# Last stage of a two-layer image kernel: reordered, with its sums made by adding DMAs in memory

### Which function is being tuned?

```python
qkv = conv1x1(W_qkv, x)                                   # x is x1 here
v_s_conv = depthwise3x3(v_s, W_dw)
attn = softmax(einsum('bhcn,bhdn->bhcd', q, k) * scale_s)
out_s = conv1x1(W_proj_s, einsum('bhcd,bhdn->bhcn', attn, v) + v_s_conv)
xf = rfft2(x)
spatial_weights = conv1x1(W_ff2, gelu(conv1x1(W_ff1, x)))
out_f = conv1x1(W_proj_f, irfft2(xf * rfft2(spatial_weights)))
gate_f = sigmoid(conv1x1(W_gsf, out_s) + b_gsf)
gate_s = sigmoid(conv1x1(W_gfs, out_f) + b_gfs)
return x + out_s * gate_s + out_f * gate_f
```

### What was edited?

`x1` goes straight from its copy in memory into the output, during the spectral stage, on SyncE's queue. Each gated branch is then added to the output by a DMA that GpSimd issues (`accum_op=ALU.add`): first the s branch, then, once that one has landed, the f branch. GpSimd's sums and the second load of `x1` are gone; the last chunk is summed in part on VectorE. The s branch has four buffers in place of two. In the last stage VectorE takes the two gate products ahead of the join and the taps; TensorE takes `columns_back` first, then `project_s`, `project_f`, `make_gate_f`; ScalarE's order follows. Around it, the last two chunks of v are made later, some orders at the end of the stage before the spectra change, and ScalarE's split of the x columns no longer waits for the s columns.

```diff
-        def base(t): return 20 + t % 2
+        def base(t): return (20, 21, 4, 5)[t % 4]
@@ SyncE
                 sp.dma_start(flat(x1_in(t)), x1_d[edge(t)]).then_inc(x1_loaded[t % 4], 16)
+                sp.dma_start(image_rows(out, edge(t)), x1_d[edge(t)]).then_inc(out_seeded[t % 4], 16)
-            skewed([(0, reload_x1), (3, store_y)])
+            all_moved(sp, out_seeded)
+            for s in base_stored:
+                sp.wait_ge(s, (STEPS // 4 - int(s is base_stored[3])) * 16)
@@ TensorE
             def ahead(t):
                 if t == STEPS - 3:
+                    make_v(30)
                     project_s(0)
                 if t == STEPS - 2:
                     make_gate_f(0)
+                    make_v(31)
                     project_s(1)
...
-            skewed([(1, after(2, project_s)), (0, columns_back), (1, after(1, make_gate_f)), (2, project_f)])
+            skewed([(0, columns_back), (0, project_third), (1, after(3, project_s)), (2, project_f), (1, after(1, make_gate_f))])
@@ ScalarE
-                done(act, cols_made, t)
+                done(act, cols_x_made, t)
...
-            skewed([(1, after(2, copy_out_s)), (0, copy_half), (0, gather_next_y), (0, copy_first_row), (1, after(1, finish_gate_f)),
+            skewed([(2, after(1, finish_gate_f)), (0, copy_half), (0, gather_next_y), (0, copy_first_row), (1, after(2, copy_out_s)),
                     (2, finish_gate_s), (0, make_late_seed)])
@@ VectorE
-                done(dve, y_done, t, 2)
+                moved(dve, base_stored, t, 4)
                 v.tensor_tensor(flat(base(t)), bank[:, s_bank(t), :], flat(gate_s(t)), ALU.mult).then_inc(weighted_s, 1)
...
-            skewed([(0, taps_ahead), (0, join_halves), (0, taps_on), (3, before_last(gate_out_f)),
-                    (3, before_last(gate_out_s)), (0, taps_end)])
+            skewed([(3, before_last(gate_out_s)), (3, before_last(gate_out_f)), (0, join_halves), (0, taps_ahead), (0, taps_on),
+                    (0, taps_end)])
@@ GpSimd
-            def add_x1(t):
+            def add_base(t):
                 done(pool, weighted_s, t)
-                moved(pool, x1_reloaded, t)
-                g.tensor_tensor(flat(base(t)), flat(base(t)), flat(x1_again(t)), ALU.add).then_inc(base_done, 1)
-            def finish(t):
-                done(pool, base_done, t)
-                done(pool, gated, t)
-                g.tensor_tensor(flat(y_out(t)), flat(y_out(t)), flat(base(t)), ALU.add).then_inc(y_done, 1)
-            skewed([(0, before_last(add_x1)), (0, before_last(finish))])
+                moved(pool, out_seeded, t)
+                g.dma_start(image_rows(out, edge(t)), flat(base(t)), accum_op=ALU.add).then_inc(base_stored[t % 4], 16)
+            def add_y(t):
+                if t < STEPS - 1:
+                    done(pool, gated, t)
+                    moved(pool, base_stored, t)
+                else:
+                    pool.wait_ge(last_y_done, 1)
+                    moved(pool, out_seeded, t)
+                g.dma_start(image_rows(out, edge(t)), flat(y_out(t)), accum_op=ALU.add).then_inc(y_stored[t % 4], 16)
+            skewed([(0, before_last(add_base)), (1, add_y)])
```

More of the change, by code:

```diff
@@ L306, in x1_in @@
         def x1_in(t): return 28 + t % 2
-        def x1_again(t): return 4 + t % 2
         def y_in(t): return 6 + t % 2
@@ L341, in turned_bank, with s_bank @@
         def turned_bank(t): return 2 if t < STEPS - 1 else 7
-        first_v, double_v = 3, 29
-        early_pairs, first_tap = 7, 10
+        first_v, early_pairs, first_tap = 3, 7, 10
         late_first, late_steps = 4, 25
         def v_at(t):
-            if t < double_v:
+            if t < STEPS - 3:
                 return (t - first_v,) if t >= first_v else ()
-            n = double_v - first_v + 2 * (t - double_v)
-            return n, n + 1
-        def s_bank(t): return (0, 7, 5)[t % 3]
+            return (26,) if t == STEPS - 3 else (27, 28) if t == STEPS - 2 else (29,)
+        def s_bank(t): return (0, 5, 7)[t % 3]
         def small_out():
@@ L443, in conv_seq_kernel @@
         s_made = stage("s_made")
-        cols_made = stage("cols_made")
+        cols_x_made, cols_made = stage("cols_x_made"), stage("cols_made")
         split_x = stage("split_x")
@@ L461, in conv_seq_kernel @@
         outf_done = stage("outf_done")
+        first_row_in = sem("first_row_in")
         first_row_made = sem("first_row_made")
@@ L471, in conv_seq_kernel @@
         weighted_s = stage("weighted_s")
-        base_done = stage("base_done")
         gated = stage("gated")
-        y_done = stage("y_done")
-        last_chain = sem("last_chain")
         last_y_done = sem("last_y_done")
@@ L505, in conv_seq_kernel @@
         x1_loaded = [sem(f"x1_loaded{i}") for i in range(4)]
-        x1_reloaded = [sem(f"x1_reloaded{i}") for i in range(2)]
+        out_seeded = [sem(f"out_seeded{i}") for i in range(4)]
+        base_stored = [sem(f"base_stored{i}") for i in range(4)]
         y_stored = [sem(f"y_stored{i}") for i in range(4)]
@@ L789, in make_s, with add_gram_early, add_gram_late @@
                 last.then_inc(s_made, 1)
-            skewed([(0, read_out), (1, turn_out), (2, project), (3, turn_x1), (4, make_ff1), (5, add_gram), (5, make_s)])
+            def add_gram_early(t):
+                if t < STEPS - 2:
+                    add_gram(t)
+            def add_gram_late(t):
+                if t >= STEPS - 2:
+                    add_gram(t)
+            skewed([(0, read_out), (1, turn_out), (2, project), (3, turn_x1), (4, make_ff1), (5, add_gram_early), (5, make_s),
+                    (5, add_gram_late)])
             def columns(t):
@@ L800, in columns @@
                 for k in range(4):
-                    mm(bank[:, 0, k * 128:(k + 1) * 128], plane_x[:, edge(t) * GROUP + k, :],
-                       square("col_fwd"), start=True, stop=True)
+                    last = mm(bank[:, 0, k * 128:(k + 1) * 128], plane_x[:, edge(t) * GROUP + k, :],
+                              square("col_fwd"), start=True, stop=True)
+                last.then_inc(cols_x_made, 1)
                 if t == 0:
@@ L871, in project_s @@
                     pe.wait_ge(small_dve, 13)
+                    pe.wait_ge(v_saved, 2)
+                    all_done(pe, split_x)
+                if t == 1:
+                    all_done(pe, products)
+                if t == 2:
                     all_done(pe, v_saved)
-                    all_done(pe, split_x)
-                if t == 2:
-                    all_done(pe, products)
                 done(pe, conv1, pair_of(t))
@@ L906, in columns_back @@
                 last.then_inc(outf_turned, 1)
-                if t == 0:
+                if t == 1:
+                    pe.wait_ge(first_row_in, 1)
                     mm(bank[:, 4, 0:128], ring[:, first_y, 0:128], square("col_inv_a"), start=True, stop=True
@@ L919, in project_f, with project_third @@
                 mm(bank[:, 6, :], weight("gate_fs"), flat(outf(t)), start=True, stop=True).then_inc(outf_made, 1)
-            skewed([(1, after(2, project_s)), (0, columns_back), (1, after(1, make_gate_f)), (2, project_f)])
+            def project_third(t):
+                if t == 1:
+                    project_s(2)
+            skewed([(0, columns_back), (0, project_third), (1, after(3, project_s)), (2, project_f), (1, after(1, make_gate_f))])
         @block.scalar
@@ L1028, in make_gelu, with gelu_last, gelu_on @@
                 op(flat(gelu(t)), bank[:, 5, :], ACT.Gelu).then_inc(gelu_done, 1)
-            skewed([(1, copy_out), (3, copy_x1_t), (5, before_last(keep_s)), (4, make_gelu), (2, round_x1)])
+            def gelu_last(t):
+                if t >= STEPS - 2:
+                    make_gelu(t)
+            def gelu_on(t):
+                if t < STEPS - 2:
+                    make_gelu(t)
+            skewed([(1, copy_out), (4, gelu_last), (3, copy_x1_t), (5, before_last(keep_s)), (4, gelu_on), (2, round_x1)])
             def exponents(t):
@@ L1088, in make_early_seed @@
                 for e in range(early_pairs):
-                    if t == max(chunks_for(e) + first_v, first_tap - 1 + 3 * e):
+                    if t == max(chunks_for(e) + first_v, first_tap - 2 + 3 * e):
                         make_seed_v(e)
@@ L1124, in ahead @@
                 if t == STEPS - 3:
+                    save_v(30)
                     copy_out_s(0)
@@ L1127, in ahead @@
                     finish_gate_f(0)
+                    save_v(31)
                     copy_out_s(1)
@@ L1165, in _ @@
             all_done(act, back_done)
-            op(ring[:, first_y, 0:128].rearrange("p (g c) -> p g c", c=GROUP), inverse[:, :, 0, :], ACT.Copy)
             gather_y(0)
-            skewed([(1, after(2, copy_out_s)), (0, copy_half), (0, gather_next_y), (0, copy_first_row), (1, after(1, finish_gate_f)),
```

(13 more changed lines are left out.)

### What did one profiled run look like?

One profiled execution on the slowest core, in us unless ns is written; L12 is line 12 of the kernel. 1 busy time (PEld: TensorE's weight loads), 2 busy tenths in 40 slices (PEclk: granted clock), 3 DMA queues, 4 the chain that ended last, 5 costly groups with the idle time before them and its releaser, 6 DMA issues.

```text
span 787.9 us, 15491 instructions; the slowest of 8 cores (782.9 to 787.9 us)
## 1 busy us (share of the span) xinstructions
PE 695.9 (88%) x4129; PEld 540.9 (69%) x4129; DVE 584.8 (74%) x952; ACT 457.3 (58%) x1099; POOL 308.2 (39%) x331
## 2 busy tenths in 40 slices
PE   1799999999779999997799899999878888888885
PEld 1789888898669989896688788887644444334442
DVE  4989999995167878776344999999347878778763
ACT  2366766675347666665478677777644444444442
POOL 4011010110015555555032566766315555555554
PEclk9899999999889999999999999999999999999999
DMA  7893333332545565551011111112102222222223
GB/s 192 220 263 99 99 94 95 104 95 70 146 121 161 171 174 163 175 169 51 27 54 42 42 54 42 54 47 63 41 15 80 79 66 72 80 81 80 82 80 121
DMA packets 56259, 78.04 MB, mean 99 GB/s; under 512 B 5096, under 2 KB 23280, under 8 KB 56176
## 3 DMA queue, kind: packets, MB, share of 16 engines
q1 hardware_dynamic: 51072, 68.11, 29.4%
q0 software_dynamic: 5104, 8.93, 4.6%
HBM read 51.86 MB, written 25.17 MB: 98 GB/s over the span
## 4 chain that ended last, share of the span: by engine, by line
PE 72%; DVE 12%; issue 8%; ACT 4%; DMA 2%; DVEq 1%; ACTq 0%; SPq 0%; POOL 0%; POOLq 0%
PE bank L823 7%; PE bank L676 5%; PE bank L878 4%; PE bank L678 4%; PE bank L698 4%; PE bank L711 4%; PE bank L734 4%; PE bank L904 4%; PE bank L705 4%; PE bank L831 3%; DVE ring L1451 3%; PE bank L879 3%; PE bank L810 3%; PE bank L801 3%; PE bank L787 3%
## 5 line engine op out<-in xcount | busy, mean ns | idle before, releaser
L1451 DVE SCALAR_TENSOR_TENSOR ring<-plane_a,taps,ring 128x1024 f32<-128x1024 f32 x112 | 162.3, 1450 | 9.8 <-ACT ring L1084 7.2
L1227 DVE SCALAR_TENSOR_TENSOR ring<-plane_a,taps,ring 128x1024 f32<-128x1024 f32 x105 | 132.7, 1277 | 6.6 <-PE bank L678 4.3
L1619 POOL TENSOR_TENSOR ring<-ring 128x512 f32<-128x512 f32 x31 | 60.5, 1950 | 103.2 <-DVE ring L1515 103.2
L1575 POOL TENSOR_TENSOR ring_r<-ring,ring_r 128x512 fp32r<-128x512 f32 x31 | 39.9, 1289 | 116.2 <-ACT ring_r L1005 116.2
L1554 POOL DMA_DIRECT2D ring_r<-in_patches x32 | 17.0, 536 | 151.2 <-PE bank L678 151.2
L823 PE MATMUL bank<-ring,squares 128*128 128x260 f32 x256 | 63.1, 390 | 6.0 <-DVE ring L1432 6.0
L823 PEld LDWEIGHTS bank<-ring,squares 128*128 128x128 f32 x256 | 48.4, 193 | 26.8 <-issue 20.3
L1120 ACT ACTIVATE ring<-bank,vectors 128x512 f32<-128x512 f32 x32 | 22.0, 687 | 66.0 <-DVE ring L1522 64.5
L878 PE MATMUL bank<-plane_a,mix 128*128 128x512 f32 x64 | 34.8, 625 | 27.9 <-DVE ring L1515 27.9
L676 PE MATMUL bank<-ring,plane_a 128*128 128x128 f32 x256 | 59.4, 316 | 0.0
L1605 POOL TENSOR_TENSOR ring<-ring 128x8 f32<-128x8 f32 x32 | 25.1, 786 | 87.5 <-DVE ring L1432 87.5
(11 more groups left out here) (189 smaller groups left out, 1915.1 us busy)
## 6 DMA issues: line engine op xcount, KB each, us to landing
ring<-x_scratch SPq DMA_DIRECT2D x64, 256.0 KB, 2.7
ring_r<-in_patches POOLq DMA_DIRECT2D x32, 256.0 KB, 3.0
q_scratch<-ring SPq DMA_DIRECT2D x32, 256.0 KB, 2.0
ring<-q_scratch SPq DMA_DIRECT2D x32, 256.0 KB, 3.2
ring<-in_x SPq DMA_DIRECT2D x32, 256.0 KB, 3.9
x_scratch<-ring SPq DMA_DIRECT2D x32, 256.0 KB, 2.4
out<-ring SPq DMA_DIRECT2D x32, 256.0 KB, 3.1
plane_a<-in_x SPq DMA_DIRECT2D x14, 512.0 KB, 10.5
```

The costliest lines, as they stand in the source:

```text
L1227: v.scalar_tensor_tensor(out=eight(parts(n)), in0=tap_rows(n, own[m]), scalar=taps0[:, own[m]:own[m] + 1], in1=eight(parts(n) if m else se ...
L1451: v.scalar_tensor_tensor(out=eight(convs_v(n)), in0=tap_rows(edge_pair(n), own[m]), scalar=taps1[:, own[m]:own[m] + 1], in1=eight(convs_v( ...
L1619: g.tensor_tensor(flat(base(t)), flat(base(t)), flat(x1_again(t)), ALU.add).then_inc(base_done, 1)
```

### How fast was the old version?

| what | value |
|---|---|
| time, median of 3 (lowest to highest) | 791.2 us (788.19 to 792.02) |
| the profiled execution, its time and span | 789.51 us, 787.9 us |
| busy share of the span: PE, DVE, ACT, POOL | 88%, 74%, 58%, 39% |
| 660 to 720 us (last stage): PE, DVE, ACT, POOL busy | 49.97, 46.09, 27.91, 32.69 us |
| the same stretch: granted clock, DMA share, GB/s | 1.00, 0.27, 79 |
| 460 to 520 us (spectra): PE busy, DMA share | 57.89 us, 0.17 |
| gate product on VectorE (128x512), last stage | 0.68 us each, two in each step |
| GpSimd's two sums in the last stage, mean | 2.02 and 1.59 us |
| store of 256 KB to the output, issue to landing | 3.1 us median |

### What did the forecast say?

It took a 6.85 us loop through TensorE, ScalarE and VectorE to bound the last stage. 791.2 - 24 (waits) - 3 (stage start) + 3 (end) = 767 us, range 756 to 784; faster 0.87, same 0.05, slower 0.08.

### What happened to the run time?

Run time went down by 5.9%.

The changed kernel takes 744.25 us (median; the kernel before 791.61 us in the same runs). The ratio is 0.9408, with a 95% interval of 0.9373 to 0.9442: 47 us less, where 24 were forecast. The forecast range began at 756 us. One of the four executions of the changed kernel (810.47 us) ran with a lower granted clock on four cores, as did a few of the other kernels'; ratios leave such executions out, medians do not.

A forecast was written before the change was run, and what follows sets the result against it.

The forecast's parts named there:

- this loop and this wait: Last stage: one loop through TensorE, ScalarE and VectorE takes 6.85 us a step; TensorE loses one wait, 27.9 us over 25 steps.
- the gate products come first on VectorE: Last stage: gate products at the head of VectorE's step, belonging to the step before, take join and tap out of the loop.
- TensorE's own pace: Last stage: TensorE's step without the loop, 5.66 us, read from the last steps, in which no tap is left.
- 24 of 27.9 us of waits: Last stage: 24 us of TensorE's wait counted as gained, since steps with three taps would still hold it up at times.
- the tap at 1.45 us beside the sums and 1.28 without: VectorE's taps: 1.45 us in the mean, 1.28 in the chain; the difference taken to be GpSimd's sums, which go.
- VectorE, at 5.3 us a step: Last stage: VectorE busy 46.09 of 60 us, 5.3 us of a 6.85 us step, below TensorE's 5.66.
- 3 us for idle time at the start of the last stage: Start of the last stage: some idle time lost too, about 3 us gained as an estimate.
- little for the spectral stage: Spectral stage: TensorE busy 57.89 of 60 us, so little gained.
- The end was to cost 3 us: Kernel's end: the last store becomes an adding DMA behind GpSimd's issue, about 3 us more.
- The feared case: Adding DMAs take over three times a plain one, one after another: two need 7.3 us a step, about 805 us; slower 0.08.

### Why the prediction had the direction right and the size wrong

**The main cause.** The last stage was held by a loop between three engines, 6.85 us a chunk: TensorE's `project_s` and columns, ScalarE's copy, VectorE's join, a tap and both gate products, back to `project_s`, whose bank the second product frees. The new orders open it. With everything else of the change kept and only the orders of TensorE, ScalarE and VectorE put back, the kernel took 789.05 us, against 744.25 with the new ones and 790.89 for the kernel before; a step was 6.85 us again, and 5.19 us in the changed kernel.

**Right: what bounded the stage.** The forecast named this loop and this wait. Its explanation, that the loop opens because the gate products come first on VectorE, was too narrow. With VectorE's order alone put back the kernel took 746.13 us, the same as the changed kernel. With TensorE's and ScalarE's put back it took 755.47 us, and the loop stayed open there as well, at 5.53 us a step. Either VectorE's new order or the new orders of TensorE and ScalarE open it. In TensorE's order the columns come before the bank is asked for, so that the way from them through copy, join, tap and products, about 4.9 us by their durations, has the 0.9 us of columns beside it and needs 4.0, less than the 5.19 us of TensorE's own work. In VectorE's order the products no longer stand behind join and tap.

**Wrong, and the larger part of the miss: TensorE's own pace.** The forecast took 5.66 us as TensorE's own pace, from steps in which no tap was left, counted waits alone, and took 24 of 27.9 us of waits as the gain. The pace is 5.19 us. The 5.66 us held losses of another kind: in the chain, `make_gate_f` stood behind 0.11 us of "issue" and took 1.10 us for two matrix products that take 0.86 us behind other products. It comes there only one short `columns_back` after the product that ScalarE still has to copy out for it; that copy ended at 764.27 us, and the products began at 764.52. The profile names no releaser, so that this is the wait is worked out; that the order causes it is shown by the changed kernel with the old orders of TensorE and ScalarE, in which both losses came back. The other 0.12 us are at `project_s`, 0.99 in place of 0.86. Lines of the chain of the kernel before, in a step that the forecast called free:

```profile
764.41 0.11 issue
764.52 1.10 PE bank L887 x2
...
767.34 0.99 PE bank L878 x2
```

The busy time hid it: 49.97 of 60 us from 660 to 720 us, which is 5.7 us in each 6.85 us step and seemed to agree with 5.66. But a first matrix product behind a wait is longer by 0.24 us, and that counts as busy. Taken part by part from the same chain (0.89 for the columns, 0.86 for each of five pairs), the sum is 5.19. The step then falls by 1.66 us and not by 1.1: about 1.09 of waits, 0.24 behind them at `project_s`, 0.11 and 0.24 at `make_gate_f`. With the old orders of TensorE and ScalarE in the changed kernel the last two came back alone: steps of 5.53 us, 11 us in all. Over the stage TensorE's work became 45.0 us shorter (212.1 to 167.1 us), 21 more than the 24 forecast. By an estimate from the steps, 0.57 us in each of some 27 of them, 15 of the 21 are this pace, and 4 are waits that the forecast left uncounted: all 27.9 us went, also those in steps with three taps.

**Right in kind: VectorE's taps and GpSimd's sums slow each other; the size was missed.** The forecast put the tap at 1.45 us beside the sums and 1.28 without, and took VectorE, at 5.3 us a step, to be under TensorE's 5.66; it is over TensorE's true 5.19. With the new orders and the sums still on GpSimd, the kernel took 757.53 us: a tap took 1.63 us in the mean (that it is more than 1.45 because the products that start the sums now come right ahead of the taps was not tested), VectorE was busy 58.75 of 60 us, and chunks came each 6.0 us. VectorE had become the bound. The 63 taps of the stage took 102.3 us with the sums beside them and 80.3 without, and the stage was 20.2 us longer; the plain store at the end gave 5.3 us of that back. (The two profiled cores also differ by 3.3 us before their first column product, where cores of one kernel differ by up to 5 us.) So the adding DMAs are worth 13 us once the loop is open, by what they take off VectorE. With the loop closed they are worth nothing in this stage: 213.1 us with them and the old orders, 212.1 in the kernel before. The two parts need each other: 33 us without the adding DMAs (5.8 of them ahead of the last stage in the changed kernel, by changes that both share), 2 us without the new orders, 47 with all. The sums suffer too: GpSimd's first one took 1.26 us in the kernel before where no tap was left, and 2.02 in the mean beside taps. The Trainium skill, "SBUF — State Buffer", section "Who interferes with whom", states that a VectorE instruction with two inputs from SBUF contends with a GpSimd instruction that reads SBUF. The traces agree: a tap has both its inputs there, and two of them took 3.54 us beside a GpSimd sum and 2.67 us with none.

**Missed in size: the stretch ahead of the last stage and the end.** The forecast gave 3 us for idle time at the start of the last stage and little for the spectral stage; up to the first `columns_back` 5.8 us went. Which of the small changes there (the earlier release of ScalarE's split, the place of the taps' seeds, the later v chunks) did it was not tested. The end was to cost 3 us and cost 5.5. The trace of the changed kernel shows its path, in the chain of waits from 726 to 743 us:

```profile
727.47 0.87 PE bank L886 x2
...
729.18 0.67 DVE ring L1541
...
729.91 4.64 DMA out<-ring
...
735.74 1.14 POOLq L190
```

The s branch of the last chunk but one is sent at 729.91 and lands 4.64 us later (the chain names its f product, L1541, as the releaser, but by the code this DMA waits for the s product, L1534, which ended at 729.24); only then may its f branch be added, and the last chunk, summed on VectorE by 733.57 us (its last sum, L1550, starts at 732.88 and takes 0.69), stands behind that in GpSimd's program order. With the sums on GpSimd and a plain store TensorE's work ended 6.6 us before the span did, against 11.9.

**The feared case did not come.** The forecast's way to 805 us was adding DMAs that take over three times as long as plain ones, so that two need 7.3 us a step; no row gives that 7.3. Two of 256 KB go out in each 5.19 us step and hold nothing up: TensorE was busy 60.00 of 60 us. An adding DMA took 5.3 us from issue to landing, a plain store 3.1. By their share of the DMA engines two of them took 4.2 us a step. But that leaves the DMA engines at 0.8.

### What carries over to other kernels?

Take an engine's own pace from the durations of its parts where each stands behind another of its own instructions, never from a stretch that looks free or from its busy share: restarts behind a wait count as busy, and each engine order that feeds an engine too late leaves such restarts in every step. When several engines form a loop, see in which place one of them could do independent work between the value that it sends off and the one that it takes back; one reordering may be enough. After opening the loop, ask which engine is next within a few tenths of a microsecond, since relief that was worth nothing with the loop closed (GpSimd's sums taken off) was worth 13 us with it open.

### What did the runs show of the hardware?

- A DMA that adds into memory used over twice the engine time of a plain one: from 600 to 720 us, 46 of them in the changed kernel took a share of 0.80 of the 16 DMA engines, which is 2.1 us of all engines for each; the 36 plain loads and stores of the kernel before took 0.27, 0.9 us each.
- The first of a pair of 128x512 matrix products behind a wait makes the pair 1.10 us long, and 0.86 when the engine comes from another product, with the granted clock at 1.00 (2.4 GHz) in both.
- Copying 8.4 MB from memory to memory during the spectral stage raised the DMA share there from 0.17 to 0.31 and cost TensorE nothing that shows: from the first column product to the first `columns_back` every core took 185.6 or 185.7 us, with the copy and in the kernel with the sums on GpSimd and no such copy.
